# Attention and mixture-of-experts block on one core: the first key head's part of the weights ahead of the rest

## The diff under test

The head now loads and splits only the quarter that belongs to key head 0 of each of the six pieces (512 of 2048 columns; "slice"), and PE's first unit waits for these six slices (`slice_low`) alone. The other three quarters ("rest") are loaded behind, with Wv and Wk in three transfers each, one for each key head. Their splits stand in the order `SPLITS`: Wv's rest and the rests of stages 0 and 1 at the end of the head, and then two pieces per tile of the first unit (rest of stage 2 and Wo's first piece; rest of stage 3 and Wo's second; rest of Wk and Wo's third), and Wo's fourth alone in the last tile. Wk and Wv are staged and kept with the key head outermost, so that a slice is a contiguous stretch in the buffer. The first sequence is normalised by DVE (`first_norm`) in place of POOL. DVE's two mask casts, with their wait for the constants, go behind the variances.

One split of 1536 columns has come in ahead of the piece of Wo, and the copy of `keys` stands behind both. The diff:

```diff
@@ -52,7 +52,7 @@
-        wkv = [sb(f"wkv_{n}", [P, DC, KV, 2 * DH], FP16) for n in ("high", "low")]
+        wkv = [sb(f"wkv_{n}", [P, KV, DC, 2 * DH], FP16) for n in ("high", "low")]
@@ -108,7 +108,10 @@
+        slice_loaded = [sem(f"slice_loaded{n}") for n in range(DC + 2)]
         stage_loaded = [sem(f"stage_loaded{n}") for n in range(DC + 2)]
+        slice_high = sem("slice_high")
+        slice_low = sem("slice_low")
         w_high = sem("w_high")
         w_low = sem("w_low")
@@ -192,13 +195,19 @@
-        def weight_parts(n):
+        SPLITS = (5, 0, 1, 2, STAGES, 3, STAGES + 1, 4, STAGES + 2, STAGES + 3)
+
+        REST_LOADS = [16] * DC + [16 * (KV - 1)] * 2
+
+        def weight_parts(n, lo, hi):
 
             if n < DC:
-                return stage[n], [w[:, n, :] for w in wq]
+                cols = slice(lo * G * DH, hi * G * DH)
+                return stage[n][:, cols], [w[:, n, cols] for w in wq]
             if n < STAGES:
                 m = n - DC
-                return (stage[n].rearrange("p (c g d) -> p c g d", g=KV, d=DH), [w[:, :, :, m * DH:(m + 1) * DH] for w in wkv])
+                return (stage[n].rearrange("p (g c d) -> p g c d", g=KV, d=DH)[:, lo:hi, :, :].rearrange("p g c d -> p (g c) d"),
+                        [w[:, lo:hi, :, m * DH:(m + 1) * DH].rearrange("p g c d -> p (g c) d") for w in wkv])
             m = n - STAGES
             return wo_stage[m], [w[:, G * m:G * (m + 1), :].rearrange("p h d -> p (h d)") for w in wo]
@@ -231,12 +240,23 @@
+            def load_part(n, lo, hi, landed):
+                if n < DC:
+                    cols = slice(lo * G * DH, hi * G * DH)
+                    sp.dma_start(stage[n][:, cols], w_q[n * P:(n + 1) * P, cols]).then_inc(landed, 16)
+                else:
+                    w = (w_k, w_v)[n - DC]
+                    for g in range(lo, hi):
+                        sp.dma_start(stage[n].rearrange("p (g c d) -> p g c d", g=KV, d=DH)[:, g, :, :],
+                                     w.rearrange("(c p) n -> p c n", p=P)[:, :, g * DH:(g + 1) * DH]).then_inc(landed, 16)
+            for n in range(STAGES):
+                load_part(n, 0, 1, slice_loaded[n])
+            for n in SPLITS:
+                if n < STAGES:
+                    load_part(n, 1, KV, stage_loaded[n])
             for n in range(DC):
-                sp.dma_start(stage[n], w_q[n * P:(n + 1) * P, :]).then_inc(stage_loaded[n], 16)
-            for n, w in ((DC, w_k), (DC + 1, w_v)):
-                sp.dma_start(stage[n].rearrange("p (c n) -> p c n", c=DC), w.rearrange("(c p) n -> p c n", p=P)).then_inc(stage_loaded[n], 16)
-            for n in range(DC):
-                sp.wait_ge(w_low, min(n + 2, DC + 1))
+                sp.wait_ge(w_low, SPLITS.index(n + 1) + 1)
                 sp.dma_start(wo_stage[n].rearrange("p (h n) -> p h n", h=G),
@@ -343,8 +363,7 @@
                                         ALU.subtract, ALU.mult).then_inc(xn_ready, 1)
 
             def head():
-                for i in range(NT):
-                    norm(0, i)
+                pass
@@ -372,12 +391,18 @@
 
-            def split_high(n):
+            def slice_of_high(n):
+                act.wait_ge(slice_loaded[n], 16)
+                whole, (high, low) = weight_parts(n, 0, 1)
+                nc.scalar.activation(high, whole, ACT.Copy, scale=W_SCALE).then_inc(slice_high, 1)
+
+            def split_high(m):
+                n = SPLITS[m]
                 if n < STAGES:
-                    act.wait_ge(stage_loaded[n], 16)
+                    act.wait_ge(stage_loaded[n], REST_LOADS[n])
                 else:
-                    act.wait_ge(stage_loaded[n - STAGES + 1], 32)
-                whole, (high, low) = weight_parts(n)
+                    act.wait_ge(stage_loaded[n - STAGES + 1], REST_LOADS[n - STAGES + 1] + 16)
+                whole, (high, low) = weight_parts(n, 1, KV)
                 nc.scalar.activation(high, whole, ACT.Copy, scale=W_SCALE).then_inc(w_high, 1)
 
@@ -394,11 +419,13 @@
             def head():
                 root(0)
+                slice_of_high(0)
+                slice_of_high(1)
                 for i in range(NT):
                     turned_x(0, i, tr_ps[i % 2])
-                for n in range(STAGES):
-                    split_high(n)
-                act.wait_ge(w_low, STAGES)
+                    slice_of_high(2 + i)
+                for m in range(3):
+                    split_high(m)
 
@@ -477,6 +504,8 @@
+                    if c is None and s == 1:
+                        act.wait_ge(w_low, 1)
@@ -495,7 +524,9 @@
                     else:
-                        split_high(STAGES + s)
+                        split_high(3 + 2 * s)
+                        if s < NT - 1:
+                            split_high(4 + 2 * s)
                 if prepare:
@@ -506,15 +537,27 @@
-            dve.wait_ge(loaded, ALL_LOADS)
-            nc.vector.tensor_copy(ident_b[:], ident[:]).then_inc(masks_cast, 1)
-
-
-            nc.vector.tensor_scalar(future_b[:], beyond[:], NEG * GATE_NORM, None, ALU.mult).then_inc(masks_cast, 1)
-
-            def split_low(n):
-                dve.wait_ge(w_high, n + 1)
-                whole, (high, low) = weight_parts(n)
+            def masks():
+                dve.wait_ge(loaded, ALL_LOADS)
+                nc.vector.tensor_copy(ident_b[:], ident[:]).then_inc(masks_cast, 1)
+
+
+                nc.vector.tensor_scalar(future_b[:], beyond[:], NEG * GATE_NORM, None, ALU.mult).then_inc(masks_cast, 1)
+
+            def slice_of_low(n):
+                dve.wait_ge(slice_high, n + 1)
+                whole, (high, low) = weight_parts(n, 0, 1)
+                nc.vector.scalar_tensor_tensor(out=low, in0=whole, scalar=W_SCALE, in1=high, op0=ALU.mult,
+                                               op1=ALU.subtract).then_inc(slice_low, 1)
+
+            def first_norm(i):
+                dve.wait_ge(newton_step, 8)
+                nc.vector.tensor_scalar(x_in[:, i, :], x_in[:, i, :], mv[:, i, 0:1], rstd[:, i:i + 1],
+                                        ALU.subtract, ALU.mult).then_inc(xn_ready, 1)
+
+            def split_low(m):
+                dve.wait_ge(w_high, m + 1)
+                whole, (high, low) = weight_parts(SPLITS[m], 1, KV)
                 nc.vector.scalar_tensor_tensor(out=low, in0=whole, scalar=W_SCALE, in1=high, op0=ALU.mult,
                                                op1=ALU.subtract).then_inc(w_low, 1)
@@ -558,11 +601,17 @@
                 variances(0)
+                masks()
                 refine(0)
                 for i in range(NT):
+                    first_norm(i)
+                slice_of_low(0)
+                slice_of_low(1)
+                for i in range(NT):
                     x_low(0, i, tr_ps[i % 2])
-                for n in range(STAGES):
-                    split_low(n)
+                    slice_of_low(2 + i)
+                for m in range(3):
+                    split_low(m)
@@ -716,7 +765,9 @@
-                        split_low(STAGES + s)
+                        split_low(3 + 2 * s)
+                        if s < NT - 1:
+                            split_low(4 + 2 * s)
@@ -851,7 +902,7 @@
-                                               wkv[w][:, d, gn, :], start=(d == 0 and m == 0),
+                                               wkv[w][:, gn, d, :], start=(d == 0 and m == 0),
@@ -908,7 +959,7 @@
                 if c is None:
-                    pe.wait_ge(w_low, STAGES)
+                    pe.wait_ge(slice_low, STAGES)
                 if c is not None:
```

## The program it belongs to

```
x  = layernorm(h)                       # per token
q, k, v = x @ Wq, x @ Wk, x @ Wv        # 512 -> 2048, 512, 512
y  = causal softmax attention of rotary(q), rotary(k) with v
S  = S * exp(log_sigmoid(k)/16) + softmax(k) v^T ;  o_gla = softmax(q) S     # per token
o  = (0.5 * y + 0.5 * o_gla) @ Wo       # 2048 -> 512
```

## Where the time went without the edit

| | us |
|---|---|
| median of 3 runs (2852.21, 2853.92, 2853.81) | 2853.81 |
| the profiled execution, as a whole | 2849.18 |
| its span, first to last instruction | 2846.7 |
| PE's first projection starts at | 39.26 |
| first unit's last work on PE ends, and PE's first scores start, at about | 95.67 |

### Its profile

The page is one execution under the profiler, slowest core; times in us unless marked ns, Lnnn a source line. Parts: engine busy times, 40 slices in busy tenths (PEclk is TensorE's granted clock), DMA queues, the critical chain, the costliest instruction groups (busy, mean ns, idle before and its releaser), DMA issues. The chain is left out here.

```text
span 2846.7 us, 52441 instructions
## 1 busy us (share of the span) xinstructions
PE 2587.8 (91%) x16740; PEld 1707.8 (60%) x16740; DVE 1940.2 (68%) x4731; ACT 1554.0 (55%) x4655; POOL 1547.8 (54%) x1623
## 2 busy tenths in 40 slices
PE   3899999999999999999999999999984899979882
PEld 2566666666666666666666666666653444447761
DVE  5677667767777776777777767767754777747661
ACT  4566556656665555666566555656543333237661
POOL 3556545655655565566556545655521566646563
PEclk9899999999999999999999999999996999989996
DMA  4500000000000000000000000000002222339986
GB/s 170 187 1 16 1 31 1 16 31 1 1 16 31 1 16 30 2 1 16 31 1 2 15 31 1 1 31 1 1 1 108 95 70 78 129 113 280 261 232 149
DMA packets 65355, 156.78 MB, mean 55 GB/s; under 512 B 13367, under 2 KB 14647, under 8 KB 64256
## 3 DMA queue, kind: packets, MB, share of 16 engines
q1 hardware_dynamic: 48624, 132.91, 13.7%
q0 software_dynamic: 16384, 16.33, 3.2%
q10 hardware_dynamic: 80, 4.19, 0.4%
HBM read 120.31 MB, written 81.40 MB: 71 GB/s over the span
## 5 line engine op out<-in xcount | busy, mean ns | idle before, releaser
L407 ACT ACTIVATE prob<-score_ps,neg_max 128x512 f32<-128x512 f32 (+3 forms) x512 | 271.8, 531 | 289.9 <-DVE neg_max L570 260.0
L284 POOL TENSOR_TENSOR parts<-qk,rope 128x640 f32<-128x640 f32 x128 | 197.0, 1539 | 368.7 <-issue 312.1
L801 PE MATMUL out_ps<-prob_t,val 128*128 128x512 f32 (+3 forms) x1024 | 305.8, 442 | 14.0 <-ACT prob_t L413 13.1
L774 PE MATMUL score_ps<-kr_t,qr_t 128*128 128x512 f16 (+3 forms) x1536 | 284.7, 301 | 13.0 <-ACT prob L407 11.2
L578 DVE TENSOR_SCALAR prob<-prob,inv_sum 128x512 f32<-128x512 f32 (+3 forms) x512 | 272.6, 532 | 18.0
L801 PEld LDWEIGHTS out_ps<-prob_t,val 128*128 128x128 f32 x1024 | 186.9, 192 | 129.4 <-issue 64.5
L449 ACT ACTIVATE soft<-qk,neg_top 128x128 f32<-128x128 f32 x640 | 247.1, 387 | 5.6 <-DVE neg_top L592 2.1
L570 DVE TENSOR_REDUCE neg_max<-score_ps 128x1 f32<-128x512 f32 (+3 forms) x512 | 236.9, 482 | 7.2 <-PE score_ps L776 0.8
L313 POOL TENSOR_TENSOR decay<-keys 128x512 f32<-128x512 f32 x128 | 134.0, 1047 | 166.6 <-DVE keys L620 166.6
L847 PE MATMUL qkv_ps<-wq_high,x_t_high 128*128 128x512 f16 x512 | 195.7, 382 | 15.8 <-DVE wkv_low L518 15.8
L322 POOL TENSOR_TENSOR k_dec<-decay,keys 128x512 f32<-128x512 f32 x128 | 163.1, 1274 | 68.8 <-ACT decay L465 68.8
(11 more groups left out here) (280 smaller groups left out, 7733.7 us busy)
## 6 DMA issues: line engine op xcount, KB each, us to landing
held_expert_w<-in_L_ffn_W_gate_dram SPq DMA_DIRECT2D x32, 512.0 KB, 5.1
held_expert_w<-in_L_ffn_W_up_dram SPq DMA_DIRECT2D x32, 512.0 KB, 6.5
held_expert_w<-in_L_ffn_W_down_dram SPq DMA_DIRECT2D x32, 512.0 KB, 7.6
rows<-const_empty_dram SPq DMA_DIRECT2D x1, 10560.0 KB, 39.0
e_xg<-rows SPq DMA_DIRECT2D x32, 330.0 KB, 4.6
x_in<-_attn_hidden_states_dram SPq DMA_DIRECT2D x8, 1024.0 KB, 5.6
x_acc<-_attn_hidden_states_dram SPq DMA_DIRECT2D x8, 1024.0 KB, 5.3
x<-x_acc SPq DMA_DIRECT2D x8, 1024.0 KB, 4.4
```

The source lines that it names most:

```text
L284: nc.gpsimd.tensor_tensor(parts[:, 1, :].rearrange("p (h d) -> p h d", d=HALF), qk[:].rearrange("p (h d) -> p h d", d=HALF), rope[:, i, 1: ...
L407: nc.scalar.activation(prob[:, i % 2, 0:w], score_ps[i % 2][:, 0:w], ACT.Exp, bias=neg_max[:, j:j + 1], accum_out=row_sum[:, j:j + 1]).the ...
L774: nc.tensor.matmul(score_ps[i % 2][:, 0:w], qr_t[p][:, q_, h, i * P:(i + 1) * P], kr_t[p][:, k_, 0:w], start=(n == 0), stop=False)
L801: nc.tensor.matmul(out_ps[:, j * P:SEQ], val[p][:, j, :], prob_t[:, j, j * P:SEQ], start=(j == 0), stop=False, skip_group_check=True)
```

## Forecast, written ahead of the run

The prediction took a serial chain in the head, with PE idle until 39.26 us, as the bound. Saving 19.5 there less 2.5 in the first unit gave 17.0, so 2853.81 - 17.0 = 2836.8 us, range 2832 to 2843.5.

## Measured

Run time went down by 0.7%.

The changed kernel took 2831.97 us, the median of 4 runs (2831.82 to 2836.27); the kernel before 2853.01 (4 runs, 2851.72 to 2853.92). The ratio is 0.993, 95% interval [0.9913, 0.9947]: 15 to 25 us less, about 21. The profiled execution took 2832.08 (span 2830.3) where that of before took 2849.18 (2846.7): 17.1 less. The prediction's sum was 17.0. Most of what follows asks why the medians differ by 21, and whether the agreement of 17.1 with 17.0 is more than luck.

A forecast was written before the change was run, and what follows sets the result against it.

The forecast's parts named there:

- The prediction's sum: Whole kernel: 19.5 us saved in the head less 2.5 lost in the first unit, 17.0 us gained.
- steps (a) to (d): Head: masks moved back, norms on DVE, ten short DVE instructions, transfers in time; PE starts at 19.8, saving 19.5 us.
- the rival of late transfers: Head and first unit: weight transfers come late, tile 0 loses 4 to 5 us more; gain 8 to 15, chance 0.19.
- the mechanism: First unit, tiles 0 to 2: an extra rest ahead of Wo's piece makes `keys` 1.7 us late and lengthens the tiles.
- three terms: First unit: tiles become longer by 0.5, 1.7 and 0.3 us, 2.5 in all.
- the 0.16 us: First unit before: DVE's split begun 0.29 us ahead of POOL's product's end took 2.45, not 2.29; read as lock-out.
- The low clock level: First unit: PE stays at clock 0.5, costing 24.8 us if all shows, 2861.6 us; chance 0.03.
- The rival that the gain does not carry: Behind the first unit: a wait that did not move eats the gain, 2853 us; chance 0.05.
- the term of 4.6: Whole kernel: the median lies 4.6 us above the profiled execution, so the forecast starts from 2853.81, not 2849.18.
- More is gained: Head and first unit: PE warm into the first tile, third tile hidden; gain 18.5 to 20, 2834 to 2835; chance 0.13.

The follow-up runs named there:

- PE kept at work: Changed kernel plus extra 128-column products of two masks in PE's pauses of head and first unit; 2826.31 us, ratio 0.9908 against the kernel before.

## Looking back

### Why the prediction was right, and where a size was off

**The head, steps (a) to (d): right.** The last Newton step ends at 11.46 (11.6 predicted), the norms at 13.42 (13.5) with 0.48 each, DVE's last slice at 19.55 (19.8), PE starts at 19.61. 19.65 us are saved (19.5). PE's wait in front of the first projection is for DVE's slice, not for a DMA: the rival of late transfers is out, and Wo's first piece took 5.4 us as in the earlier trace rows.

**The first unit: the mechanism right, three terms too small.** Predicted losses 0.5, 1.7 and 0.3; measured 0.53, 1.99 and 0.76, together 3.28 for 2.5. The first tile, put at 6.13 as before, took 6.38: ten products start 0.43 us apart in place of nine, before the spacing falls to 0.22. So 16.1 us come to the attention, not 17.0. `keys` is 1.8, 2.0 and 1.7 late in the three tiles (predicted 1.7 in each), and the copy of `qk` follows it. In the second tile the rest began 5.50 behind the copy (5.08 in the first), since DVE was busy until then, and took 2.59; `keys` was 0.3 later than predicted. The Trainium skill, SBUF — State Buffer, Who interferes with whom, has the rule by which the prediction read the 0.16 us of the earlier trace rows, that a DVE instruction with two inputs in SBUF and a POOL instruction that reads SBUF lock each other out. The three rests of the unit agree with it: 2.47, 2.59 and 2.00 for 1.76 alone, each with its end 1.6 us behind that of POOL's product. In the third tile the 0.46 that it lost beyond the forecast is the 0.49 for which ACT waited for PE. The stretches of this tile in the changed kernel and in the one with PE kept at work:

```profile
51.04:64.42 13.38, 9.48 (x49) 6.17 (x48) 10.72 (x14) 8.65 (x22) 7.78 (x9) 0.74 0.23 80
```

```profile
50.40:63.19 12.79, 8.97 (x73) 6.28 (x73) 11.16 (x14) 8.54 (x22) 7.37 (x8) 1.00 0.27 82
```

At a PEclk of 1.00 the wait was gone and the tile 0.6 shorter. The low clock level, a rival at 0.03 with 24.8 us, did act, and the sign that the prediction named for it, a PEclk below 0.84 over the unit, came:

```profile
19.61:79.55 59.94, 39.33 (x191) 24.99 (x191) 45.77 (x55) 36.19 (x86) 29.13 (x31) 0.79 0.39 132
```

But it cost this tile half a microsecond and not a share of 24.8: behind the first tile, ACT's copies of `qk` wait for PE in this tile alone. The last tile, at a PEclk of 0.62, is as long as before, where it ran at 0.61.

**The sum on the profiled execution: 2832.2 predicted, 2832.08 measured, and by luck so close.** The change's own part is 16.1, not 17.0, and the rest are parts which cancel. Up to the first product with the state 17.5 us are gained (111.5 to 94.0): the 16.1, and 1.4 more, where before ran the eight products ahead of it at the low level (4.12 us at 107.58; the changed kernel took 2.42 at 91.72). In the attention 2.2 more are gained (2016.8 to 2014.6); behind it 3.3 are lost (718.4 to 721.7 from the last such product to the end of the span); and the time around the span is 0.7 less (1.8 for 2.5). The change touches neither the attention nor what lies behind it. The rival that the gain does not carry is out: the span is 16.4 shorter.

**The step that failed: "its median of three runs lies 4.6 higher, so 2853.81 - 17.0".** It carried the distance between before's profiled execution and its median over to the changed kernel, as if it belonged to every kernel. It belongs to the execution: of the changed kernel's two profiled ones the first is 0.1 above its median, the second 4.4 below. Where the sum was tried, the term of 4.6 measured -0.1, and that is nearly all of the 4.8 us by which 2836.8 missed. What such a distance is made of, the eleven profiles show in part. The attention's length goes with the number of places of low PEclk in it: without one 2014.4 to 2014.6 us (five profiles, two of them the changed kernel's), with one 2016.6, with two 2016.8 and 2016.9, with three 2018.6 and 2019.0, with four 2019.9, which makes some 1.1 to 2.1 us for each. Before's profile has two. What lies behind the attention varies more: 721.7 us in the changed kernel's first profile, 716.8 in its second, 716.8 to 722.1 over the eleven. That is most of the 5.1 us by which these two executions of one kernel differ behind the first exponential, and no run tells what it is. So a few microseconds of the 19 to 21 can be such places that before's runs had and the changed kernel's had not; that before's other runs had more of them is not shown, since they left no trace. "More is gained" (2834 to 2835 by PE coming warm into the first tile) was nearer to the median than the forecast, but not for its reason: PE's first projections still took 0.61 to 0.63 us. The measured median, 2831.97, lies at the very end of the stated range (2832 to 2843.5).

**Left open.** Why the places of low PEclk come as often as they do, and why the stretch behind the attention varies: but for the changed kernel each has one profile, and whether the kernel or the execution sets these, no run tells. For the same reason the kernel with extra products is shown to be faster as a whole, by 5.7 to 5.9 us between medians, but only 2.8 of them are shown to come from its edit.

### What to carry to other kernels

Work that waits for all weights can start when the share that its first products read is there: split that share first, give the long serial operation to the engine that waits anyway, and count what the rest will displace in the stage where it lands. Beside such a stage read PE's granted clock tile by tile, since an engine that seems to have slack by its busy time can be the last one at half its clock. A prediction of half a per cent is made from one profile against one profile; what lies between that execution and the median is not the kernel's, and belongs in the range and not in the sum.

### What the runs showed of the hardware

**PEclk can read 1.00 where PE runs at its low level.** The changed kernel from PE's start to the first copy of `qk`, as a stretch and as two rows of PE's timeline:

```profile
19.60:25.99 6.39, 6.30 (x24) 2.82 (x24) 5.10 (x3) 3.26 (x3) 0.00 (x0) 1.00 0.83 272
```

```profile
20.43 0.63 PE L898 MATMUL qkv_ps<-wq_high,x_t_low 128*128 128x512 f16 x1
...
24.21 0.38 PE L898 MATMUL qkv_ps<-wq_high,x_t_low 128*128 128x512 f16 x1
```

Ten products start 0.43 us apart (512 columns at 1.2 GHz), the last of this width is followed after 0.22 (at 2.4 GHz), under one and the same 1.00. With products of masks ahead of it, in the kernel that has them in the head alone, the first one takes 0.39 and the tile 4.16 us in place of 6.38. The Trainium skill, TensorE: Matmul & The Clock Gate, Part 1: The HAM clock gate, warns that the records of the gate in a trace are not always to be trusted; these rows agree. The length of a known product is the safer reading. The first tile of the kernel before reads 1.00 as well, with a first product of 0.61, so the 0.84 of the earlier trace rows and the 0.79 of the changed kernel's unit are both too high.

**The low level comes in the midst of the attention loop, and mostly at one place of it.** At the places shown PE is busy 6.3 to 7.0 of 8 us. Twelve of the fifteen places in the eleven profiles lie at the same eight products: in the 5 us ahead of them PE had stood idle 0.56, 0.67 and 1.03 us, and they take 4.1 us for 2.4. One such place, in the kernel with rests in the head and PE kept at work, and the same products of the changed kernel, which passes there at the full level behind the same pauses:

```profile
349.01 4.11 PE L856 MATMUL out_ps<-prob_t,val 128*128 128x512 f32 x8 [1.03 <-ACT prob_t L440]
```

```profile
606.00 2.42 PE L852 MATMUL out_ps<-prob_t,val 128*128 128x512 f32 x8 [1.03 <-ACT prob_t L440]
```

So the pauses alone do not decide it. In the first of these kernels the places begin at 348, 864 and 1380 us, 516 us apart, and those of the kernel with slices and POOL's norms at 868, 1380 and 1896. No edit of ours lies there.

**The time around the span** fell from 2.5 us in before's profiled execution to 1.8 in the changed kernel, and to 1.8 in the kernel with the norms alone. It holds run by run, 2.1 to 2.6 in before's runs beside the experiments and 1.7 to 1.8 in those two kernels, so some 0.6 of the 19 to 21 us lie there. Nothing in the profiles says why.
